# Last pair of heads by halves of the tokens, float16 pairs in the feed-forward, and part of the last adds and of the second norm on other engines

## The chip, the cores and the metric

The kernel runs on one core of one Trainium2 chip. The metric is the device time in microseconds (us); the median of several runs is compared. The core's engines are TensorE (matmuls, results in PSUM), VectorE, ScalarE and GpSimd (GpSimd reaches SBUF only) and SyncE, which issues the DMAs. Each engine works through its own queue in order and waits on semaphores.

## What is computed

One pre-norm transformer layer on 1024 tokens of width 512, in float32: 32 heads of width 128 with causal softmax, then a feed-forward of three 512x512 matrices of signs.

```python
x = x + attn(layernorm(x))        # q, k, v per head; scores * 192**-0.5; causal softmax; probs @ v; @ wo
h = relu(s0 * (layernorm(x) @ sign(k0))) * 2
h = relu(s1 * (ei(h) @ sign(k1))) * 2     # ei: the last 102 of 512 columns times -4
x = x + s2 * (ei(h) @ sign(k2))
```

## The kernel before

Every float32 product is made from pairs: an operand is split into a high and a low half (float16), and a product takes the three matmuls hi*hi, hi*lo, lo*hi (`halves`, `chain`). The splits are made on ScalarE (high) and on GpSimd or VectorE (low = value - high). In the feed-forward the signs are exact, so a product takes two matmuls (high, low), there with operands of type float32r.

Work goes by pairs of heads (GH = 2, heads 30 and 31 are the last). No loop sets the order: for each engine one string gives its steps in order (`TENSOR_ORDERS`, `SCALAR_ORDERS`, `VECTOR_ORDERS`, `SYNC_ORDERS`, `POOL_ORDERS`), in three parts: start, a steady part repeated 13 times, and the tail. A step is written name, number, @head. Those that matter here:

- TensorE: x1 to x7 (products for q and k of a head), u1 to u7 (for v of a pair), s0 to s7 (scores of token tile n against tiles 0 to n, 128 to 1024 columns), pv0 and pv1 (probabilities times values for tokens 0 to 511 and 512 to 1023), o0 to o7 (output projection of a token tile), add (column sum for a bound), turn8 to turn15 (transposes of the second norm's tiles 0 to 7), f0 to f23 (chains of the feed-forward, eight matmuls each, in the order of `FFN_CHAINS`: four of layer 0 on tokens 0 to 511, four of layer 1, four of layer 0 on tokens 512 to 1023, and so on).
- VectorE: m (mask and maximum of a score row), l (low half of its exponentials), a and b (gather x and u products), o (add a projected tile to the residual `res`, scaled by 1/sum), sc, sco, un (small instructions on bounds), stat, scale, rest, apply (second norm), nlo, fl (low halves of its transposes and of the hidden layers), fy (last add).
- ScalarE: e (exponential), h (its high half), pv (copy of pv from PSUM to `attn32`), ah (its high half), qk, vh, nhi, fh (other high halves), r, ro (scaling of weights), root (square root of the norm).
- GpSimd: w, s, v steps (sums and halves of weights), qk, vl, al (low halves of q and k, v, and pv), wo (halves of the output weights), fw (signs of the feed-forward from bytes).
- SyncE: t (DMA transpose of a probability row), tv (of v), l (loads), st (stores).

What sets the order around the change: score rows have two PSUM buffers (`psS`), so s(n) waits for the l of the row two before it; four PSUM banks (`psC`) serve all other products, by a string `BANKS`, and a step waits until the step before it in its bank has been read (`bank_free`); probability rows have four buffers. `attn` is one buffer: ah of the next half waits for the four o of the half before. In the tail the rows of head 30 run from 0 to 7, then those of head 31; pv1@31 needs the DMA transposes of rows 4 to 7 of head 31. Then the residual's tiles 0 to 3 have been added, their norm is taken (`norm_stats`, `norm_scale`, `norm_root`, `norm_rest`, `norm_apply`), and turn8 follows pv1@31; tiles 4 to 7 follow behind o4@31 to o7@31 while the first feed-forward chains run. `ffn_hi` makes two ScalarE passes per chain (relu in float32 at line 847, and its high half at line 849), `ffn_lo` the difference at line 1124.

## Time and profile before

| | us |
|---|---|
| median of 3 runs | 1075.13 (1074.17 to 1075.86) |
| the profiled execution | 1074.26 |
| its span in the trace | 1072.4 |
| TensorE busy | 1050.2 (98%) |
| VectorE / ScalarE / GpSimd busy | 883.6 / 735.2 / 849.1 |

The profile is one execution. Rows of "busy by stretch" give for a stretch each engine's busy us and number of instructions, then TensorE's granted clock as a share of 2.4 GHz. Rows in order of time give start, length, engine, line, operation, output and input, shapes, count, and in brackets the idle time ahead and what released it. Matmuls overlap in the pipeline, so the start of the next group, not the listed length, ends a group.

### The profile page before, as it was taken

Reading aid. Unit: us, or ns where it says so; the run is one execution under the profiler, and the core shown is the slowest. Engines: PE = TensorE matmul, PEld = TensorE weight load, DVE = VectorE, ACT = ScalarE, POOL = GpSimd, SP = SyncE. Lnnn points to the kernel's source line nnn. Section 1 sums busy time; section 2 is a strip of 40 time slices with the busy share of each in tenths; the row PEclk is TensorE's granted clock in tenths of the full one; section 3 lists DMA queues with packets and bytes.
Section 4 is the critical chain, followed back from the end, with each engine's and each line's share of the span. In section 5 each row is a group of like instructions: output and inputs, shape, how many; then the busy total and the mean of one; then the engine's idle time right before and its main releaser. Section 6 shows DMA issues by size and latency. Waiting matters only on the chain.

```text
span 1072.4 us, 18172 instructions
## 1 busy us (share of the span) xinstructions
PE 1050.2 (98%) x5590; PEld 544.9 (51%) x5590; DVE 883.6 (82%) x1735; ACT 735.2 (69%) x1401; POOL 849.1 (79%) x883
## 2 busy tenths in 40 slices
...
GB/s 197 72 109 82 167 89 168 103 135 143 103 157 91 159 110 149 119 126 153 89 150 114 157 101 136 157 76 174 87 167 106 135 144 106 144 95 155 80 1 79
DMA packets 426176, 130.98 MB, mean 122 GB/s; under 512 B 369248, under 2 KB 419936, under 8 KB 426080
## 3 DMA queue, kind: packets, MB, share of 16 engines
...
q8 instruction: 46, 0.75, 0.3%
...
## 4 chain that ended last, share of the span: by engine, by line
PE 87%; DVE 8%; issue 3%; ACT 1%; DMA 1%; POOL 0%; SPq 0%; DVEq 0%; POOLq 0%; ACTq 0%
PE psC L1202 57%; PE psS L1202 17%; PE psC L1376 12%; DVE p L1095 2%; DVE xn L995 1%; DVE rinv L1105 1%; DMA pT<-p 1%; DVE res L1115 1%; DVE psS L1088 0%; PE psS L1415 0%; DVE xb L982 0%; DVE bound L1056 0%; ACT psS L809 0%; DVE rowinv L1102 0%; DVE xb L965 0%
## 5 line engine op out<-in xcount | busy, mean ns | idle before, releaser
L1202 PE MATMUL psC<-xb,wqk 128*128 128x512 f16 (+1 forms) x1404 | 310.3, 372 | 0.8 <-DVE xb L965 0.8
L809 ACT ACTIVATE psS<-psS,negmax 128x128 f32<-128x128 f32 (+7 forms) x256 | 181.9, 710 | 139.3 <-DVE negmax L1088 138.8
L1088 DVE CUSTOM_DVE_ANT_0 psS<-psS,mask,undo_qk 128x128 f32<-128x128 f32 (+7 forms) x256 | 208.0, 821 | 76.0 <-PE psS L1202 75.9
L1202 PE MATMUL psS<-qkT 128*128 128x512 f16 (+3 forms) x1152 | 225.6, 326 | 5.2 <-DVE p L1095 5.1
L1202 PEld LDWEIGHTS psC<-xb,wqk 128*128 128x128 f16 x1404 | 134.9, 98 | 142.8 <-issue 0.9
L1202 PE MATMUL psC<-wos,attn 128*128 128x512 f16 x768 | 195.6, 381 | 5.4 <-POOL attn L628 4.6
L1376 PE MATMUL psC<-pT,v 128*128 128x512 f16 (+3 forms) x1152 | 197.6, 326 | 2.6 <-DMA pT<-p 2.6
L1095 DVE SCALAR_TENSOR_TENSOR p<-psS,p 128x128 f16<-128x128 f32 (+7 forms) x256 | 190.3, 751 | 8.8 <-ACT p L817 8.3
L1115 DVE SCALAR_TENSOR_TENSOR res<-psC,rinv,res 128x512 f32<-128x512 f32 x256 | 184.5, 745 | 11.0 <-PE psC L1202 8.7
L817 ACT ACTIVATE p<-psS 128x128 f16<-128x128 f32 (+7 forms) x256 | 163.6, 646 | 11.5
L1202 PEld LDWEIGHTS psS<-qkT 128*128 128x128 f16 x1152 | 107.0, 98 | 118.3 <-issue 11.1
L1376 PEld LDWEIGHTS psC<-pT,v 128*128 128x128 f16 x1152 | 108.9, 98 | 96.3 <-DVE res L1115 2.1
L1202 PE MATMUL psC<-xb,wuv 128*128 128x512 f16 x630 | 150.1, 379 | 0.2 <-DVE res L1115 0.2
L609 POOL TENSOR_TENSOR qkT<-qk,qkT 128x512 f16<-128x512 f32 x120 | 138.2, 1158 | 10.0 <-ACT qkT L795 8.9
L500 POOL TENSOR_TENSOR wqk<-raw,wqk 128x512 f16<-128x512 f32 x124 | 128.8, 1039 | 16.2 <-ACT wqk L783 6.7
L494 POOL TENSOR_TENSOR wqk<-raw,one 128x512 f16<-128x512 f32 x122 | 115.9, 950 | 25.5 <-ACT raw L763 20.7
L795 ACT ACTIVATE qkT<-qk 128x512 f16<-128x512 f32 x120 | 73.6, 624 | 71.0 <-DVE qk L995 41.8
L1202 PEld LDWEIGHTS psC<-wos,attn 128*128 128x128 f16 x768 | 71.3, 98 | 78.4 <-issue 7.4
L628 POOL TENSOR_TENSOR attn<-attn 128x512 f16<-128x512 f32 x64 | 74.1, 1158 | 46.3 <-ACT attn L836 46.3
L995 DVE SCALAR_TENSOR_TENSOR qk<-psC,qk 128x512 f32<-128x512 f32 x120 | 97.4, 821 | 9.4 <-PE psC L1202 7.3
L1202 PEld LDWEIGHTS psC<-xb,wuv 128*128 128x128 f16 x630 | 60.7, 98 | 70.2 <-DVE res L1115 1.4
L763 ACT ACTIVATE raw<-raw,bound 128x1024 f32<-128x1024 f32 x64 | 73.3, 1146 | 33.0 <-DVE bound L1059 33.0
...
## 6 DMA issues: line engine op xcount, KB each, us to landing
...
pT<-p SPq DMA_TRANSPOSE x256, 3.5
...
v<-vT SPq DMA_TRANSPOSE x60, 3.4
...
```

Source lines behind the costliest of these rows:

```text
L494: nc.gpsimd.tensor_tensor(hi, src, one[:, :].to_broadcast([P, src.shape[1]]), ALU.mult) \
L500: nc.gpsimd.tensor_tensor(lo, src, hi, ALU.subtract).then_inc(lo_sem, 1)
L609: nc.gpsimd.tensor_tensor(lo, qk32[:, AT[n], :], hi, ALU.subtract).then_inc(qk_lo_done[n], 1)
L628: nc.gpsimd.tensor_tensor(attn[:, LO, :], attn32[:, c, :], attn[:, HI, :], ALU.subtract) \
L809: nc.scalar.activation(row, row, ACT.Exp, bias=negmax[:, n:n + 1], scale=-1.0, accum_out=rowsum[:, h % 2, n:n + 1]) \
L817: nc.scalar.activation(parts_of(n)[:, :, HI, :], psS[:, n % 2, 0:(n + 1) * P].rearrange("p (k s) -> p k s", s=P), ACT.Copy, scale=UP).then ...
L995: nc.vector.scalar_tensor_tensor(to, product, OUT_DOWN, base32, ALU.mult, ALU.add).then_inc(ready[n], 1)
L1088: nc.vector.tensor_tensor_reduce(row, row, mask[:, S - width:S], undo_qk[:, h % 2:h % 2 + 1], 3e38, ALU.add, ALU.min, negmax[:, n:n + 1]). ...
L1095: nc.vector.scalar_tensor_tensor(parts[:, :, LO, :], psS[:, n % 2, 0:(n + 1) * P].rearrange("p (k s) -> p k s", s=P), UP, parts[:, :, HI, ...
L1115: nc.vector.scalar_tensor_tensor(res[:, t, :], psC[:, BANK["o", h, t], :], rinv[:, t:t + 1], res[:, t, :], ALU.mult, ALU.add).then_inc(add ...
L1202: last = nc.tensor.matmul(out_ap, w, x, start=k == 0, stop=k == len(terms) - 1)
L1376: last = nc.tensor.matmul(o, a, b, start=(kt == 0 and k == 0), stop=(kt == count - 1 and k == 2))
```

## The change

- The last pair is worked by halves of the tokens: rows 0 to 3 of heads 30 and 31, then rows 4 to 7 of both (`half_at`, `row_at` number them so), so tokens 0 to 511 are through both heads before the second half's pv.
- For the last pair the copy to `attn32` goes: ScalarE takes the high half from PSUM, VectorE the low half (`attention_lo`, al on VectorE).
- Twelve of the last pair's sixteen residual adds (`LATE`: tiles 0 to 3 of both heads, tiles 4 to 7 of head 30) become a scaled copy on ScalarE (ok) and an add on GpSimd (oa), through three buffers.
- The second norm's root is computed on VectorE by three refinement steps from a bit pattern (`norm_refine`), and the norm of tiles 0 to 3 is applied on GpSimd. Its transposes tr8 to tr11 use the four `psC` banks.
- The feed-forward's operands become float16; the scales move into the signs and into the last add, so `ffn_hi` is one ScalarE pass and `ffn_lo` reads PSUM. Layers 1 and 2 begin with six of eight matmuls (fp) ahead of the last hidden block.
- The tail's orders and banks are new; the start and the steady part keep theirs, with other waits around `invert_sums`.

The new tail orders (cut) and the core of the diff; the strings stand in the order TensorE, ScalarE, VectorE, SyncE, GpSimd:

```diff
+    x4@29 x5@29 u1@30 s6@28 s7@28 x6@29 add0@30 x7@29 pv1@27 o0@27 s0@29 s1@29 u2@30 pv0@28 s2@29 s3@29 o1@27
+    o2@27 o3@27 x1@30 s4@29 s5@29 add0@31 pv1@28 s6@29 s7@29 x2@30 x3@30 x4@30 x5@30 x6@30 add2@28 x7@30 o4@27
+    o5@27 x1@31 o6@27 o7@27 u3@30 x2@31 s0@30 s1@30 pv0@29 x3@31 x4@31 x5@31 s2@30 s3@30 x6@31 x7@31 o0@28 o1@28
+    o2@28 o3@28 pv1@29 o4@28 s0@31 s1@31 o5@28 o6@28 u4@30 o7@28 s2@31 s3@31 u5@30 u6@30 u7@30 s4@30 s5@30 o0@29
+    o1@29 o2@29 o3@29 s6@30 s7@30 add2@30 o4@29 o5@29 o6@29 pv0@30 o7@29 s4@31 s5@31 pv0@31 o0@30 o1@30 o2@30
+    o3@30 s6@31 s7@31 o0@31 o1@31 o2@31 o3@31 pv1@30 o4@30 o5@30 o6@30 o7@30 pv1@31 tr8@30 tr9@30 tr10@30
+    tr11@30 o4@31 o5@31 o6@31 o7@31 f0@30 f1@30 f2@30 f3@30 fp4@30 f4@30 f5@30 turn12@30 turn13@30 turn14@30
+    turn15@30 f6@30 f7@30 f8@30 f9@30 f10@30 f11@30 fp12@30 f12@30 f13@30 fp14@30 f14@30 f15@30 f16@30 f17@30
+    f18@30 f19@30 fp20@30 f20@30 f21@30 f22@30 f23@30""")
...
+    h0@30 h1@30 e2@30 e3@30 pv0@29 qk2@31 h2@30 qk0@31 h3@30 ah1@28 pv1@29 e0@31 e1@31 h0@31 h1@31 ah0@29 e2@31
+    e3@31 h2@31 h3@31 vh3@30 e4@30 h4@30 e5@30 h5@30 vh2@30 ah1@29 vh1@30 mo0@30 e6@30 qk1@31 qk3@31 e7@30 h6@30
+    h7@30 ah0@30 ro0@30 e4@31 e5@31 h4@31 ok0@30 h5@31 ah0@31 ok1@30 ok2@30 ok3@30 e6@31 ok0@31 h6@31 e7@31
+    h7@31 ok1@31 ok2@31 ok3@31 ah1@30 ok4@30 ok5@30 ok6@30 ok7@30 ah1@31 nhi8@30 nhi9@30 nhi10@30 nhi11@30
+    fh0@30 fh1@30 fh2@30 fh3@30 fh4@30 nhi12@30 nhi13@30 nhi14@30 nhi15@30 fh5@30 fh6@30 fh7@30 fh8@30 fh9@30
...
+    l1@30 a2@31 a3@31 a4@31 a5@31 m2@30 m3@30 a6@31 a7@31 o0@28 o1@28 l2@30 l3@30 o2@28 o3@28 o4@28 m0@31 m1@31
+    o5@28 o6@28 l0@31 l1@31 b4@30 o7@28 m2@31 m3@31 b5@30 l2@31 l3@31 b6@30 b7@30 m4@30 m5@30 o0@29 l4@30 o1@29
+    o2@29 l5@30 m6@30 o3@29 m7@30 sco0@30 o4@29 un0@30 o5@29 o6@29 l6@30 l7@30 al0@30 m4@31 m5@31 o7@29 inv0@30
+    l4@31 l5@31 al0@31 m6@31 inv0@31 m7@31 l6@31 inv1@30 l7@31 stat8@30 stat9@30 al1@30 stat10@30 stat11@30
+    scale2@30 rest2@30 inv1@31 al1@31 nlo8@30 nlo9@30 nlo10@30 nlo11@30 o4@31 o5@31 o6@31 o7@31 stat12@30
+    stat13@30 stat14@30 stat15@30 scale3@30 fl0@30 fl1@30 fl2@30 fl3@30 rest3@30 apply12@30 apply13@30
+    apply14@30 apply15@30 nlo12@30 fl4@30 nlo13@30 nlo14@30 nlo15@30 fl5@30 fl6@30 fl7@30 fl8@30 fl9@30 fl10@30
+    fl11@30 fy0@30 fl12@30 fl13@30 fl14@30 fl15@30 fy1@30 fy2@30 fy3@30 fy4@30 fy5@30 fy6@30 fy7@30""")
...
+    lqk0@30 t4@28 t5@28 lqk0@31 t6@28 t7@28 lo0@28 tv1@28 t0@29 tv3@28 t1@29 tv2@28 t2@29 t3@29 t4@29 lk0@30
+    t5@29 t6@29 t7@29 t0@30 t1@30 t2@30 t3@30 tv0@30 lk2@30 t0@31 lk1@30 t1@31 lo0@30 t2@31 t3@31 t4@30 t5@30
+    tv2@30 t6@30 t7@30 t4@31 tv1@30 t5@31 tv3@30 t6@31 t7@31 st0@30 st1@30 st2@30 st3@30 st4@30 st5@30 st6@30
...
+    qk0@30 wqk0@31 sa0@31 sb0@31 qk2@30 sq0@31 qk1@30 vl0@30 qk3@30 wo0@28 al0@28 al1@28 qk2@31 qk0@31 wo0@29
+    al0@29 al1@29 vl2@30 vl1@30 qk3@31 qk1@31 wo0@30 vl3@30 wo0@31 oa0@30 oa1@30 oa2@30 oa3@30 oa0@31 fw0@30
+    oa1@31 oa2@31 oa3@31 oa4@30 apply8@30 apply9@30 apply10@30 apply11@30 oa5@30 oa6@30 oa7@30 fw1@30 fw2@30""")
...
+IN_TWO = [k for k, (layer, n) in enumerate(FFN_CHAINS) if layer and n % 4 == 0]
...
+def half_at(h, c):
+
+    return GH * h + c if h < LAST_PAIR else GH * LAST_PAIR + 2 * c + h % GH
+
+
+def row_at(h, n):
+
+    return 4 * half_at(h, n // 4) + n % 4
+
+
+LATE = 12
+
+
+def is_late(h, t):
+
+    return h >= LAST_PAIR and row_at(h, t) < 8 * LAST_PAIR + LATE
...
-        w_all = sb("w_all", [P, 3, DC, D], F32R)
-
-        with nc.sbuf_tensor("xb", [P, 8, 2, 2, CH], F16) as xb, nc.sbuf_tensor("pT", [P, 2, BLOCKS, P], F16) as pT:
-            pass
+        w_all = sb("w_all", [P, 3, DC, D], F16)
...
+        x2T, h1T = ([xb[:, 4 * n + 2 * k:4 * n + 2 * k + 2, :, :, :].rearrange("p w a d s -> p w (a d) s") for k in range(NC)]
+                    for n in range(2))
...
+            def add_late(h, t):
+
+                k = row_at(h, t) - NT * LAST_PAIR
+                pool.wait_ge(late_scaled, k + 1)
+                if h == LAST_PAIR:
+                    pool.wait_ge(added, added_at(h - 1, t) + 1)
+                else:
+                    pool.wait_ge(added_late, row_at(h - 1, t) - NT * LAST_PAIR + 1)
+                nc.gpsimd.tensor_tensor(res[:, t, :], res[:, t, :], scaled_out[:, k % 3 * CH:(k % 3 + 1) * CH], ALU.add) \
+                    .then_inc(added_late, 1)
+
+            def norm_apply(n):
+
+                t = n % NT
+                pool.wait_ge(norm_ready, 1)
+                nc.gpsimd.tensor_scalar(xn[:, t, :], res[:, t, :], mv[:, t, 0:1], nrm[:, 4, t:t + 1],
+                                        ALU.subtract, ALU.mult).then_inc(xn_early, 1)
...
             def attention_hi(h, c):
-                act.wait_ge(pv_kept, 2 * h + c + 1)
-                wait(act, done["o"], 8 * h + 4 * c)
-                nc.scalar.activation(attn[:, HI, :], attn32[:, c, :], ACT.Copy) \
+                at = half_at(h, c)
+                wait(act, done["o"], 4 * at)
+                if h < LAST_PAIR:
+                    act.wait_ge(pv_kept, at + 1)
+                    src, scale = attn32[:, at % 2, :], 1.0
+                else:
+                    act.wait_ge(done["pv"], at + 1)
+                    src, scale = psC[:, BANK["pv", h, c], :], PV_DOWN
+                nc.scalar.activation(attn[:, HI, :], src, ACT.Copy, scale=scale) \
                     .then_inc(hi_done["pv"], 1)
+
+            def scale_output(h, t):
+
+                k = row_at(h, t) - NT * LAST_PAIR
+                act.wait_ge(done["o"], row_at(h, t) + 1)
+                act.wait_ge(rinv_done, LAST_PAIR + k // 4 + 1)
+                act.wait_ge(done["x"], 7 * (H - 2))
+                wait(act, added_late, k - 2)
+                nc.scalar.activation(scaled_out[:, k % 3 * CH:(k % 3 + 1) * CH], psC[:, BANK["o", h, t], :], ACT.Copy,
+                                     scale=rinv[:, h % 2, t:t + 1]).then_inc(late_scaled, 1)
 
...
-                act.wait_ge(scl_ready, 1)
-                if m >= 4:
-                    act.wait_ge(h_lo, m - 3)
-                nc.scalar.activation(relu[:, m % 4, :], psC[:, bank, :], ACT.Relu,
-                                     scale=scl2[:, layer:layer + 1]).then_inc(relu_done, 1)
-                nc.scalar.activation((h1T, h2T)[layer][c][:, HI, do, :], psC[:, bank, :],
-                                     ACT.Relu, scale=scl2[:, layer:layer + 1]).then_inc(h_hi, 1)
+                nc.scalar.activation((h1T, h2T)[layer][c][:, HI, do, :], psC[:, bank, :], ACT.Relu).then_inc(h_hi, 1)
...
+            def norm_refine(b):
+
+                ve, y, square, half = (nrm[:, k, :] for k in (0, 4, 3, 5))
+                dve.wait_ge(ve_done, b + 1)
+                wait(dve, xn_early, 4 * (b - NC))
+                link(nc.vector.tensor_scalar(y.bitcast(U32), ve.bitcast(U32), -0.5, 1597463007.0, ALU.mult, ALU.add))
+                for step in range(3):
+                    up = X2_UP if step == 2 else 1.0
+                    link(nc.vector.tensor_tensor(square, y, y, ALU.mult))
+                    link(nc.vector.scalar_tensor_tensor(half, square, -0.5 * up, ve, ALU.mult, ALU.mult))
+                    if step < 2:
+                        link(nc.vector.scalar_tensor_tensor(y, half, 1.5, y, ALU.add, ALU.mult))
+                nc.vector.scalar_tensor_tensor(y, half, 1.5 * X2_UP, y, ALU.add, ALU.mult).then_inc(norm_ready, 1)
+                dve.wait_ge(norm_ready, b - NC + 1)
...
+            def attention_lo(h, c):
+
+                dve.wait_ge(hi_done["pv"], half_at(h, c) + 1)
+                nc.vector.scalar_tensor_tensor(attn[:, LO, :], psC[:, BANK["pv", h, c], :], PV_DOWN, attn[:, HI, :],
+                                               ALU.mult, ALU.subtract).then_inc(lo_done["pv"], 1)
...
-                nc.vector.tensor_tensor(hT[:, LO, do, :], relu[:, m % 4, :], hT[:, HI, do, :].bitcast(F32),
-                                        ALU.subtract).then_inc(h_lo, 1)
+                nc.vector.scalar_tensor_tensor(hT[:, LO, do, :], psC[:, bank, :], 0.0, hT[:, HI, do, :],
+                                               ALU.max, ALU.subtract).then_inc(h_lo, 1)
...
-                nc.vector.tensor_scalar_mul(scl2[:, :], scl[:, :], 2.0).then_inc(scl_ready, 1)
+                link(nc.vector.tensor_scalar(above[:, :], scl[:, :], 0.0, None, ALU.is_gt))
+                link(nc.vector.scalar_tensor_tensor(minus[:, :], scl[:, :], 0.0, above[:, :], ALU.is_lt, ALU.subtract))
+                link(nc.vector.scalar_tensor_tensor(sized[:, :], scl[:, :], 8.0, minus[:, :], ALU.mult, ALU.mult))
+                nc.vector.scalar_tensor_tensor(y_scale[:, :], sized[:, 0:1], sized[:, 1:2], scl[:, 2:3], ALU.mult, ALU.mult) \
+                    .then_inc(scl_ready, 1)
+                nc.vector.tensor_scalar_mul(slope0[:, :], minus[:, 0:1], -2.0).then_inc(scl_ready, 1)
...
+                span = {None: (0, 8), 0: (0, 6), 1: (6, 8)}[part]
+                for i in range(*span):
+                    last = nc.tensor.matmul(psC[:, bank, :], *terms[i], start=i == 0, stop=i == 7)
+                if part != 0:
+                    last.then_inc(f_done, 1)
```

## Rows read from the trace of the kernel before

**Rows 1.** Busy by stretch: PE, PEld, DVE, ACT, POOL, granted clock, DMA share, GB/s
```profile
100.00:900.00 800.00, 795.52 (x4176) 390.44 (x4174) 670.45 (x1310) 563.93 (x1077) 706.39 (x729) 1.00 0.68 129
...
1007.00:1008.00 1.00, 1.00 (x4) 0.35 (x3) 0.18 (x1) 0.00 (x0) 1.00 (x3) 0.50 1.15 214
...
1012.00:1013.00 1.00, 0.82 (x4) 0.42 (x5) 1.00 (x2) 0.00 (x0) 0.00 (x0) 1.00 0.08 16
```
**Rows 2.** TensorE in order of time, the tail
```profile
970.92 6.64 PE L1202 MATMUL psC<-xb,wqk 128*128 128x512 f16 x30
977.39 2.75 PE L1202 MATMUL psC<-wos,attn 128*128 128x512 f16 x12
...
987.19 4.38 PE L1376 MATMUL psC<-pT,v 128*128 128x512 f16 x24 [1.06 <-DMA pT<-p]
...
997.42 2.59 PE L1202 MATMUL psS<-qkT 128*128 128x512 f16 x12
...
1006.28 4.31 PE L1202 MATMUL psC<-wos,attn 128*128 128x512 f16 x12 [3.67 <-POOL attn L628]
1012.18 4.38 PE L1376 MATMUL psC<-pT,v 128*128 128x512 f16 x24 [1.59 <-DMA pT<-p]
1016.39 1.92 PE L1215 MATMUL psS<-ident,xn 128*128 128x128 f32 x16
1019.24 2.75 PE L1202 MATMUL psC<-wos,attn 128*128 128x512 f16 x12 [0.93 <-POOL attn L628]
1022.23 7.55 PE L1202 MATMUL psC<-x2T,w_all 128*128 128x512 f32 x32 [0.24 <-DVE res L1115]
1030.61 2.03 PE L1215 MATMUL psS<-ident,xn 128*128 128x128 f32 x16 [0.83 <-DVE xn L953]
```
**Rows 3.** The chain that ended last, in order of time: start, us, what
```profile
1006.99 4.79 DMA pT<-p
...
1032.63 36.55 PE psC L1202 x160
```
**Rows 4.** Groups by line and shape, VectorE, from 900 us on: busy, mean ns
```profile
L1115 DVE SCALAR_TENSOR_TENSOR res<-psC,rinv,res 128x512 f32<-128x512 f32 x44 | 31.3, 744 | 2.0 <-PE psC L1202 1.7
...
L1088 DVE CUSTOM_DVE_ANT_0 psS<-psS,mask,undo_qk 128x1024 f32<-128x1024 f32 x4 | 5.2, 1290 | 0.7 <-PE psS L1202 0.6
...
L1095 DVE SCALAR_TENSOR_TENSOR p<-psS,p 128x1024 f16<-128x1024 f32 x4 | 4.9, 1215 | 0.0
...
L1088 DVE CUSTOM_DVE_ANT_0 psS<-psS,mask,undo_qk 128x640 f32<-128x640 f32 x4 | 3.6, 889 | 2.2 <-PE psS L1202 2.2
...
L1095 DVE SCALAR_TENSOR_TENSOR p<-psS,p 128x640 f16<-128x640 f32 x4 | 3.3, 820 | 0.9 <-ACT p L817 0.9
```
**Rows 5.** VectorE in order of time, the second norm's first half
```profile
1011.31 2.46 DVE L923 BATCH_NORM_STATS2 stats<-res 128x6 f32<-128x512 f32 x4
...
1014.74 0.16 DVE L942 TENSOR_TENSOR nrm<-nrm 128x4 f32<-128x4 f32 x1
...
1015.54 1.92 DVE L953 TENSOR_SCALAR xn<-res,mv,nrm 128x512 f32<-128x512 f32 x4
```
**Rows 6.** ScalarE in order of time, last score rows and first feed-forward chain
```profile
1001.53 1.09 ACT L809 ACTIVATE psS<-psS,negmax 128x1024 f32<-128x1024 f32 x1
...
1003.24 1.81 ACT L817 ACTIVATE p<-psS 128x896 f16<-128x896 f32 x2
...
1024.38 0.69 ACT L847 ACTIVATE p<-psC,scl 128x512 f32<-128x512 f32 x1 [4.58 <-PE psC L1202]
```
**Rows 7.** GpSimd: two lines (min/median/max ns), then two rows in order of time
```profile
L536 POOL TENSOR_TENSOR raw<-raw x30: 719/726/730, 70.5 to 959.1; 128x256 f32<-128x256 f32 x30
L628 POOL TENSOR_TENSOR attn<-attn x64: 1149/1157/1166, 64.7 to 1017.9; 128x512 f16<-128x512 f32 x64
...
1006.11 2.37 POOL L646 TENSOR_SCALAR w_all<-raw 128x512 fp32r<-128x512 uint8 x4
...
1019.08 6.02 POOL L646 TENSOR_SCALAR w_all<-raw,slope,base 128x512 fp32r<-128x512 uint8 x8
```

More of the change, by code:

```diff
@@ L98 @@
-    m5@30 o6@28 o7@28 l4@30 l5@30 m6@30 m7@30 a3@31 a4@31 l6@30 a5@31 a6@31 a7@31 o0@29 o1@29 l7@30 o2@29 o3@29
-    m0@31 m1@31 o4@29 sco0@30 l0@31 l1@31 m2@31 m3@31 o5@29 l2@31 l3@31 o6@29 un0@30 o7@29 m4@31 m5@31 o0@30
-    o1@30 l4@31 l5@31 o2@30 o3@30 m6@31 m7@31 o4@30 o5@30 o6@30 o7@30 l6@31 l7@31 o0@31 o1@31 o2@31 o3@31
-    stat8@30 stat9@30 stat10@30 stat11@30 scale2@30 rest2@30 apply8@30 apply9@30 apply10@30 apply11@30 nlo8@30
-    nlo9@30 nlo10@30 nlo11@30 o4@31 o5@31 o6@31 o7@31 stat12@30 stat13@30 stat14@30 stat15@30 fl0@30 scale3@30
@@ L103 @@
-    fl1@30 rest3@30 fl2@30 apply12@30 apply13@30 apply14@30 apply15@30 fl3@30 nlo12@30 nlo13@30 nlo14@30
-    nlo15@30 fl4@30 fl5@30 fl6@30 fl7@30 fl8@30 fl9@30 fl10@30 fl11@30 fy0@30 fl12@30 fy1@30 fl13@30 fl14@30
-    fl15@30 fy2@30 fy3@30 fy4@30 fy5@30 fy6@30 fy7@30""")
+    m5@28 o7@26 a4@29 l4@28 l5@28 a5@29 m6@28 m7@28 a6@29 a7@29 l6@28 sc0@30 l7@28 m0@29 m1@29 o0@27 l0@29 l1@29
+    b2@30 m2@29 m3@29 o1@27 o2@27 l2@29 l3@29 o3@27 m4@29 m5@29 two0@30 l4@29 l5@29 m6@29 m7@29 a2@30 sc0@31
+    a3@30 a4@30 a5@30 sco0@28 a6@30 l6@29 un0@28 o4@27 a7@30 o5@27 o6@27 o7@27 l7@29 m0@30 b3@30 m1@30 l0@30
```

251 lines of the change are left out of this document (145 added, 106 removed).

## The prediction, made before the change was run

> **What bounds the kernel now.** I read four views in this order. First the busy times by stretch: from 100 to 900 us TensorE works 795.5 of 800 us at the full clock [rows 1]. There only less TensorE work can help, and the change leaves the orders of the steady loop as they are; the waits of `invert_sums` that it rewrites are on a VectorE that TensorE does not wait for. So whatever happens, happens after 900 us. Second, TensorE in order of time over the tail [rows 2]: it waits 1.06 us at 987.2, 3.67 ahead of 1006.3, 1.59 ahead of 1012.2, 0.93 at 1019.2, 0.24 at 1022.2 and 0.83 at 1030.6. After the wait of 3.67 us the granted clock is 0.50, its lower level of 1.2 GHz [rows 1], and the twelve matmuls of 1006.28 take 4.31 us where twelve of the same shape take 2.75 at 977.39 [rows 2]: 1.56 us more. Third, the chain: it runs through the last score rows of head 31 (maximum, exponential, halves, DMA transpose), then through the feed-forward, all TensorE [rows 3]. Fourth, durations on VectorE, ScalarE and GpSimd [rows 4 to 7]. In all some 9.9 us of the tail are waits or half clock, and 160 of the 192 feed-forward matmuls take 36.55 us, 0.2284 each [rows 3], where thirty float16 ones of the same shape take 6.47 (970.92 to 977.39), 0.2157 each [rows 2].
>
> I cut the tail at two points. T is the end of s7@31 on TensorE; before, 997.42 + 2.59 = 1000.0. V is the end of pv1@31, where the transposes of the second norm can start; before, 1016.39 [rows 2]. Times such as T+6 or V+9 are us behind these points, worked out by laying each queue's instructions behind each other in the written order, each not before what it waits for, with 0.05 for a semaphore.
>
> **Up to T.** Ahead of T the new order has the same TensorE work but for pv1@30, which goes behind it (1016.39 - 1012.18 = 4.21). With no wait T would be 1000.0 - 1.06 - 4.21 = 994.7. I followed the five queues from s6@29 on. Until s4@30 every wait is met in time. Then VectorE is full: from the end of l3@31 up to l6@30 it has b6 and b7 (1.2), the maxima of rows 4 to 7 of head 30 (four between 0.89 and 1.29, 4.4), the low parts of rows 4 to 6 (0.82 to 1.1, 2.9 less overlaps of 0.08 each), seven adds of head 29 at 0.67 to 0.74 (4.9) and the small instructions of sco0 and un0 (0.75): about 13.8 us [rows 4]. TensorE has 11.7 us of work up to s4@31, which needs l6@30 because score rows have two PSUM buffers. So it waits 2.1 to 2.3 us, in part already at s7@30. s5@31 waits 0.3 for l7@30 and o3@30 0.35 for its bank, which ok0@30 on ScalarE frees. Sum 2.9, T = 997.6. Bounds: nothing, if adds slip into gaps of TensorE, to 5.5, if some twenty-five VectorE instructions each take 0.1 longer. SyncE is no bound: tv3@30 stands ahead of t6@31 and t7@31 and waits for vl3@30, which GpSimd reaches behind wo0@30, but by my count 4.8 us before SyncE does. `split_scales` puts seven small instructions (0.2 each [rows 5]) in place of one ahead of l4@29; s6@29 waits for that, with 0.6 us to spare, and 0.4 is lost if that is gone.
>
> **From T to V.** The row chain: m6, behind al0@31, ends at T+0.35, the inversion of sums at T+0.85, m7 at T+2.1; ScalarE does e6, ok0@31, h6, e7, h7 (1.09 for the longest e with 0.1 for its sum, 0.9 for h [rows 6], 0.69 for ok) from T+0.4 on and ends at T+4.8; l7 ends at T+6.05. From there it takes 0.1 to the issue, 4.79 for the DMA transpose and 0.4 to TensorE's start, which was 1012.18 [rows 2, 3]; t6 was issued 2.2 us earlier. That gives pv1@31 at T+11.35; before it was T+12.2. The other chain: TensorE has only o0 to o3@31 (2.6), pv1@30 (4.2) and o4 to o7@30 (2.6) in between. o4@30 needs al1@30, which stands on VectorE behind stat9, which waits for oa1@31 on GpSimd. GpSimd has run oa0@30 to oa0@31, then fw0 (2.37 [rows 7]), then oa1@31. An add of 512 float32 on GpSimd is not in the trace: 1.16 (512 columns with a float16 result) to 1.45 (twice the 0.73 of 256 float32 columns) [rows 7]; I take 1.3, since twice 0.73 counts the start-up twice. A scaled copy from PSUM on ScalarE I take as the 0.69 of `ffn_hi` [rows 6]. Then oa1@31 ends at T+7.7, stat9 (0.62 [rows 5]) at 8.35, al1@30 at 9.1; TensorE waits 2.3 us behind pv1@30, runs o4 to o7@30 until T+11.7, and goes on with pv1@31 at once. With 1.16 per add it is T+11.35, with 1.45 T+12.2. So V = T + 11.7 + 4.21 = T+15.9 (15.6 to 16.4); before it was T+16.4, but with 4.21 us of TensorE work less in between. V = 1013.5.
>
> The Trainium skill speaks against the adds on GpSimd: by "GPSIMD Engine Reference", section 4.1 Engine selection, elementwise work with two inputs belongs on VectorE and is about twice as slow on GpSimd. Twice the 0.744 of VectorE's add [rows 4] would be an estimated 1.49 per add and V = T+16.5, so 0.6 later than in my sum; the trace's 1.16 against 0.74 bears out a smaller ratio.
>
> **Second norm, first half.** stat10, stat11, scale2 and rest2 (ten small steps of 0.2 [rows 5], where five and a trip to ScalarE stood) end at T+13.5. The four norm applications on GpSimd lie between 0.77 (a tensor_scalar with two scalar columns) and 1.16 each [rows 7]; with 1.16 they end at T+18.2. TensorE gets to tr11 at V+1.5 = T+17.4, so it may wait 0.8 there, which the next step hides: o4 to o7@31 each wait for the PSUM bank of one tr, so for its low half on VectorE (0.6 each), and these end at V+3.9 anyway. f0 starts at V+4.7. Before, turn8 to f0 took 1022.23 - 1016.39 = 5.84 [rows 2]. In place of two ScalarE copies and a GpSimd difference (2.85 from V to the start of o4@31 at 1019.24) one ScalarE copy and one VectorE difference stand there, 0.69 + 0.75, and the transposes hide them.
>
> **Feed-forward.** f0 to f3 (32 x 0.2157 = 6.9) end at V+11.6. VectorE has the four adds (to V+6.6), four stats (2.46, to 9.1), scale3 (0.6), then fl0 to fl3, of which fl3 ends at 13.05, as f3 and its ScalarE copy set it; then rest3 (2.0) and the first norm application (V+15.65). TensorE does fp4 at 11.8, f4 at 13.1 and f5 to 15.3, and waits 0.35 for turn12; turn15 ends at V+17.55. Then 144 matmuls without a wait, since ScalarE and VectorE now need 0.69 + 0.75 per chain of 1.73: 31.1 us. TensorE ends at V+48.6; before, 1032.63 + 36.55 - 1016.39 = 52.8 [rows 2, 3]. Of these 4.2 us, 192 x 0.0127 = 2.4 are the float16 rate and 1.8 are waits and order. The weights' last parts, fw1 and fw2, move on GpSimd behind oa5 to oa7@30; fw1 would be done 2 us before f4 and fw2 later than it was, but 10 us before f12. The float16 rate is bounded by 0 and 2.4 us, and I take the row of the same shape. The final add and its store stay at 1072.4 - 1069.18 = 3.2 us. The table load that goes away with the root was beside an idle ScalarE: nothing.
>
> **Sum.** 997.6 + 15.9 + 48.6 + 3.2 = 1065.3, against a span of 1072.4: 7.1 less. The profiled execution took 1074.26, 0.87 under the median of the runs, 1075.13. Forecast 1068.0.
>
> **Rivals.** (1) VectorE costs more before T than I count: waits of 5.5 in place of 2.9 give 1070.6; for it speaks that VectorE has hardly a gap there for 20 us, against it that rows taken from a busy stretch already hold its delays. (2) Fewer waits: 0 to 1.5 before T and 1.16 per add give 1064.8 to 1066.3. (3) The clock: TensorE waits a little at five places, 2.3 us the longest. If it falls once, as after 3.67 us, that is 1.56 more, 1069.6; at each of five, 7.8, 1075.8, which is no change. Against it: it stayed at 1.00 after the wait of 1.59 [rows 1]. By "TensorE: Matmul & The Clock Gate", section "A second HAM failure mode: psum-queue depth-cycling", the Trainium skill has the clock swing between its levels where TensorE idles briefly between groups; the tail of before did not show that at waits of under 1.6. (4) Slower: GpSimd becomes the bound at tr8 to tr11. Nine adds, fw0 and four norm applications in a row stand ahead of tr11, 18.7 us in my count, and the cover is used up by the 0.8 us above. Each 0.1 us more per instruction puts 1.3 us on the end; from 0.55 more (adds of 1.85) the whole gain is gone. At 2.0 each (0.7 more for nine adds, 0.84 for four applications: 9.7) the time is 1077.7. For it: no float32 add of that size is in the trace and VectorE is busy beside it; against it: all 64 differences of `attention_lo` lie within 1.149 to 1.166 [rows 7], whatever VectorE did. (5) The float16 pairs run no faster: plus 2.4, 1070.4.
>
> **How the numbers follow.** Forecast 0.50 (1066.5 to 1069.5), (1) 0.18, (2) 0.12, (3) 0.09, (4) 0.07, (5) 0.04. About 0.2%, 2.1 us, is what a measurement of this kernel tells from no change. Under 1073.0 lie the forecast, (2), (5), most of (1) and of (3): 0.87; (4) is slower, 0.07; the rest 0.06. From 1064.8 to 1072.0 some 0.82 of the cases are held: the low end is (2), the high end is (1) with a fallen clock.
>
> **What would show it.** T near 997.6 with waits at s7@30 and s4@31 released by VectorE's low parts; a wait of about 2 us behind pv1@30 released by al1@30; pv1@31 near 1009.3; V to TensorE's end 48.6 with 0.216 per matmul; full clock throughout. It is wrong if TensorE waits ahead of tr8 for GpSimd, if a half-clock stretch appears, or if another queue's first instruction blocks (ok on ScalarE ahead of e6, h6).

## The result, and the profile after

The changed kernel takes 1077.84 us (median of eleven runs, 1076.77 to 1078.59), the kernel before 1074.98 in the same sessions (eleven runs). The ratio is 1.0028, 95% interval 1.0019 to 1.0036: slower by 0.3%, where 1068.0 was forecast. The profiled execution took 1077.84 with a span of 1076.0, against 1074.26 and 1072.4 before.

TensorE in order of time, the changed kernel; these lines answer to [rows 2]. Columns: start, duration (us), engine, line, operation, tiles, shape, count, and in brackets the idle time ahead and what ended it.

```profile
984.72 1.47 PE L1328 MATMUL psS<-qkT 128*128 128x512 f16 x6 [0.87 <-DVE p L1194]
...
991.67 2.19 PE L1328 MATMUL psS<-qkT 128*128 128x512 f16 x12 [1.24 <-DVE p L1194]
...
998.26 2.59 PE L1328 MATMUL psS<-qkT 128*128 128x512 f16 x12
...
1003.28 4.38 PE L1514 MATMUL psC<-pT,v 128*128 128x512 f16 x24
1010.35 4.44 PE L1328 MATMUL psC<-wos,attn 128*128 128x512 f16 x12 [2.69 <-DVE attn L1228]
1014.63 4.38 PE L1514 MATMUL psC<-pT,v 128*128 128x512 f16 x24
1018.85 0.61 PE L1347 MATMUL psC<-ident,xn 128*128 128x128 f32 x4
1019.93 0.63 PE L1347 MATMUL psC<-ident,xn 128*128 128x128 f32 x4 [0.48 <-POOL xn L698]
1021.99 0.63 PE L1347 MATMUL psC<-ident,xn 128*128 128x128 f32 x4 [1.43 <-POOL xn L698]
1024.04 0.81 PE L1347 MATMUL psC<-ident,xn 128*128 128x128 f32 x4 [1.43 <-POOL xn L698]
1024.64 4.30 PE L1328 MATMUL psC<-wuv,attn 128*128 128x512 f16 x12
1028.78 3.40 PE L1551 MATMUL psC<-xb,w_all 128*128 128x512 f16 x15
```

T, the end of s7@31, is at 998.26 + 2.59 = 1000.85 where 997.6 was forecast. V, the start of tr8, is at 1018.85: T+18.0, forecast T+15.9. The feed-forward's first matmul f0 starts at 1028.78: V+9.9, forecast V+4.7. The three misses are 3.25, 2.1 and 5.2. Ahead of tr9 to tr11 TensorE waits for the tile that GpSimd writes, 0.48 + 1.43 + 1.43. Twice, at 1010.35 and at 1024.64, twelve matmuls take 4.4 and 4.3 us in place of the 2.75 of [rows 2].

Busy time by stretch in the changed kernel (PE, PEld, DVE, ACT, POOL, then the granted clock) shows why, as [rows 1] did once in the kernel before:

```profile
1011.00:1012.00 1.00, 1.00 (x4) 0.31 (x3) 0.64 (x2) 0.47 (x1) 0.33 (x1) 0.50 0.15 29
1025.00:1026.00 1.00, 1.00 (x4) 0.38 (x3) 0.48 (x1) 0.48 (x1) 1.00 (x2) 0.50 0.00 0
```

The granted clock is 0.50 (1.2 GHz) behind the wait of 2.69 us and behind the three waits ahead of tr9 to tr11.

GpSimd in order of time, the changed kernel; this answers to [rows 7]:

```profile
1004.64 3.02 POOL L709 TENSOR_SCALAR w_all<-raw,slope,minus 128x512 f16<-128x512 uint8 x4
1007.62 3.72 POOL L691 TENSOR_TENSOR res<-res,wqk 128x512 f32<-128x512 f32 x3
1012.29 1.26 POOL L691 TENSOR_TENSOR res<-res,wqk 128x512 f32<-128x512 f32 x1 [0.96 <-ACT wqk L920]
1015.66 8.24 POOL L698 TENSOR_SCALAR xn<-res,mv,nrm 128x512 f32<-128x512 f32 x4 [2.10 <-DVE nrm L1030]
```

An add takes 1.24 to 1.26 (1.3 was taken), a norm application 8.24 / 4 = 2.06 (1.16 was taken). The applications also begin late, at T+14.8, as the root ends at T+14.7 (forecast T+13.5). The small step ahead of it (variance plus a constant), VectorE in the same kernel, took 1.21 where 0.2 was taken:

```profile
1012.37 1.21 DVE L1016 TENSOR_SCALAR nrm<-mv 128x4 f32<-128x4 f32 x1
```

It ends at 1013.58, and GpSimd's add of tile 4 beside it at 1012.29 + 1.26 = 1013.55.

The chain of waits of the changed kernel has the part that came as forecast (start, duration), to be held against the 36.55 for 160 of [rows 3]:

```profile
1041.72 31.09 PE psC L1551 x144
```

31.09 / 144 = 0.2159 per matmul. From f0 to this row it is 12.94 us, where 12.85 was forecast.

VectorE around `split_scales` (two in the order strings) in the changed kernel, in order of time, and GpSimd beside it:

```profile
929.84 0.89 DVE L1252 SCALAR_TENSOR_TENSOR sized<-scl,minus 128x3 f32<-128x3 f32 x1
930.76 1.20 DVE L1253 SCALAR_TENSOR_TENSOR y_scale<-sized,scl 128x1 f32<-128x1 f32 x1
...
931.94 1.14 DVE L1257 TENSOR_SCALAR slope<-slope,minus 128x4 f32<-128x4 f32 x1
```
```profile
929.66 1.05 POOL L534 TENSOR_TENSOR wqk<-raw,one 128x512 f16<-128x512 f32 x1
930.79 1.15 POOL L540 TENSOR_TENSOR wqk<-raw,wqk 128x512 f16<-128x512 f32 x1
931.90 1.16 POOL L672 TENSOR_TENSOR attn<-attn 128x512 f16<-128x512 f32 x1
```

An instruction on one to three columns takes 1.20 us, and its end, 930.76 + 1.20 = 931.96, is the end of GpSimd's instruction beside it, 930.79 + 1.15 = 931.94. The row before ends at 930.73, GpSimd's at 930.71; L1257 ends at 933.08, GpSimd's at 933.06. The seven instructions take 4.4 us, and s6@29 waits 1.89 for VectorE behind them.

### The profile page after: what moved, and what is told of

It reads as the page before. It is cut to its first block, busy times and chain, and to the rows that moved or that the text cites. A ratio compares the mean times of both kernels' runs of the same rounds, so it can differ in the third digit from the quotient of the medians.

```text
span 1076.0 us, 18176 instructions
## 1 busy us (share of the span) xinstructions
PE 1051.2 (98%) x5590; PEld 528.8 (49%) x5590; DVE 885.5 (82%) x1743; ACT 728.1 (68%) x1390; POOL 868.0 (81%) x895
## 4 chain that ended last, share of the span: by engine, by line
PE 84%; DVE 9%; issue 3%; POOL 2%; ACT 1%; DVEq 0%; POOLq 0%; ACTq 0%
PE psC L1328 53%; PE psS L1328 17%; PE psC L1514 10%; PE psC L1551 4%; DVE xn L1094 2%; DVE p L1194 2%; DVE rinv L1209 1%; POOL res L691 1%; POOL xn L698 1%; PE psS L1557 0%; DVE res L1222 0%; DVE psS L1187 0%; ACT psS L876 0%; DVE stats L1006 0%; DVE xb L1081 0%
## 5 line engine op out<-in xcount | busy, mean ns | idle before, releaser
L1328 PE MATMUL psC<-wos,attn 128*128 128x512 f16 x744 | 190.9, 382 | 4.2 <-DVE attn L1228 2.7
L1222 DVE SCALAR_TENSOR_TENSOR res<-psC,rinv,res 128x512 f32<-128x512 f32 x244 | 176.4, 745 | 12.8 <-PE psC L1328 10.4
L1328 PEld LDWEIGHTS psC<-wos,attn 128*128 128x128 f16 x744 | 69.0, 98 | 75.0 <-issue 5.1
L672 POOL TENSOR_TENSOR attn<-attn 128x512 f16<-128x512 f32 x60 | 69.5, 1159 | 37.0 <-ACT attn L910 37.0
```

What stands on the lines that cost most here:

```text
L1222: nc.vector.scalar_tensor_tensor(res[:, t, :], psC[:, BANK["o", h, t], :], rinv[:, h % 2, t:t + 1], res[:, t, :], ALU.mult, ALU.add).then_ ...
L1328: last = nc.tensor.matmul(out_ap, w, x, start=k == 0, stop=k == len(terms) - 1)
```

## Experiments

The first theory (A): three things cost time one behind the other, namely `split_scales` held up by GpSimd, al1@30 behind statistics that wait for GpSimd's adds, and GpSimd's applications; the clock falls behind each longer wait. Each of the four kernels below undoes one of them. Rivals: the cost lies elsewhere (VectorE full, low halves, ScalarE), or the waits simply add up. Each time below is the median of its own session, with the kernel before at 1074.51 to 1075.30 in them: a difference between medians of two sessions is good to some 0.8 us, and the ratio beside it is the surer number.

### One thing undone at a time

The applications of tiles 0 to 3 back on VectorE (steps of the written orders):

```diff
-POOL: oa4@30 apply8@30 apply9@30 apply10@30 apply11@30 oa5@30
+POOL: oa4@30 oa5@30
-VECTOR: rest2@30 inv1@31
+VECTOR: rest2@30 apply8@30 apply9@30 apply10@30 apply11@30 inv1@31
```

> The norms of tiles 0 to 3 of the second norm are applied on VectorE again; all else is the changed kernel. Theory A (GpSimd's 2.06 us per application set tr9 to tr11, and the idle TensorE then ran o4 to o7 of head 31 at half clock): the four applications take about 0.5 each on VectorE and are done by 1017.6, before pv1@31 ends at 1018.85; the waits of 0.48 and twice 1.43 ahead of tr9 to tr11 go, the twelve matmuls after them take 2.75 in place of 4.30, f0 starts near 1023.6 in place of 1028.78, and the time is about 1072.6, 5.2 less. If VectorE's applications are held up by GpSimd's adds beside them to 1.25 each, still 4.5 less. Rival (the low halves of the transposed tiles on VectorE and the clock set f0, GpSimd only happens to end last): the waits move to VectorE's tile xb and the time falls by 1 or less.

Measured: 1077.63 us, ratio to the kernel before 1.0034 (1.0021 to 1.0047). Nothing was won, and the rival's waits for the tile xb are not there either. VectorE in order of time, this kernel:

```profile
1012.41 1.11 DVE L1017 TENSOR_TENSOR nrm<-nrm 128x4 f32<-128x4 f32 x1
1013.56 1.24 DVE L1018 SCALAR_TENSOR_TENSOR nrm<-nrm 128x4 f32<-128x4 f32 x1
1014.83 1.19 DVE L1020 SCALAR_TENSOR_TENSOR nrm<-nrm 128x4 f32<-128x4 f32 x1
1016.05 1.19 DVE L1017 TENSOR_TENSOR nrm<-nrm 128x4 f32<-128x4 f32 x1
...
1019.58 3.73 DVE L1044 TENSOR_SCALAR xn<-res,mv,nrm 128x512 f32<-128x512 f32 x4
```
```profile
1012.23 5.00 POOL L691 TENSOR_TENSOR res<-res,wqk 128x512 f32<-128x512 f32 x4 [1.26 <-ACT wqk L911]
1017.21 6.74 POOL L702 TENSOR_SCALAR w_all<-raw,slope,base 128x512 f16<-128x512 uint8 x8
```

In the changed kernel GpSimd stood still from 1013.55 to 1015.66, waiting for the root, and the root's steps took 0.16 or 0.17 each. Here it goes on with its adds and then with the weights' conversions (L702). Four steps of the root take 1.11 to 1.24 beside the adds, the applications 0.93 each beside the conversions (0.48 in [rows 5]), and tr8 waits 2.28 us for VectorE. So theory A was incomplete: taking the applications off GpSimd brought its other work beside VectorE's root and applications.

`split_scales` at the kernel's start, where GpSimd has nothing to do:

```diff
-VECTOR, end: m5@29 two0@30 l4@29
+VECTOR, end: m5@29 l4@29
-VECTOR, start: apply7@0 nlo4@0
+VECTOR, start: apply7@0 two0@30 nlo4@0
```

> split_scales is moved on VectorE from ahead of l4@29 to the kernel's start, behind apply7 of the first norm (about 26.4 us), where GpSimd runs nothing; nothing else changes. Theory A (the seven small instructions took 4.4 us because those that read two SBUF operands or a pointer ended only with the GpSimd instruction beside them): at the new place they take 0.15 to 0.21 each, 1.3 in all; s6@29 waits no more (1.89 in the changed kernel), and the time falls by 1.2 to 1.9, as up to 0.65 of the 1.3 is not covered by VectorE's idle time at 26.4. Rival B (they are slow by themselves, through their chain of semaphores): again 4.4, the start is late by 3 or so, and the time falls by nothing or rises. Rival C (VectorE is full from 930 to 1000 anyway): the wait at s6@29 goes and turns up again at s7@30 and s4@31, and the time falls by less than 0.5.

Measured: 1075.25, ratio 1.0002 (0.9993 to 1.0011), 2.6 less than the changed kernel. VectorE in order of time, this kernel:

```profile
26.79 0.16 DVE L1252 SCALAR_TENSOR_TENSOR sized<-scl,minus 128x3 f32<-128x3 f32 x1
26.99 0.22 DVE L1253 SCALAR_TENSOR_TENSOR y_scale<-sized,scl 128x1 f32<-128x1 f32 x1
```

The same seven instructions take 0.15 to 0.22 each; s7@31 starts its run at 996.08 (998.26 in the changed kernel), and no wait has grown by more than 0.02. Rivals B and C fall. The 2.6 is more than the 1.2 to 1.9 expected: 2.2 of it lie before s7@31. In the profiled execution of this kernel (1073.77) the twelve matmuls ahead of f0 ran at full speed as well, 1.55 us less, though the waits for GpSimd were still 0.15 + 1.43 + 1.43. Its eleven times lie in two groups, 1073.4 to 1073.8 (three, with the profiled one) and 1074.7 to 1075.6 (eight, with the median); that the clock makes the two is likely from the 1.55 us, but one profile does not show it.

al1@30 ahead of the statistics on VectorE:

```diff
-VECTOR: l7@31 stat8@30 stat9@30 al1@30 stat10@30
+VECTOR: l7@31 al1@30 stat8@30 stat9@30 stat10@30
```

> al1@30, the low half of the second token half of head 30's attention, is put ahead of stat8 to stat11 on VectorE; nothing else changes. The wait of 2.69 ahead of o4 to o7 of head 30 falls to about 1.5, as ScalarE's high half ends at 1008.4. Theory A (what comes later on GpSimd sets the start of f0, whose applications begin with norm_ready at 1015.6 either way): pv1@31 ends 1 to 2.8 earlier, tr8 to tr11 wait that much longer for GpSimd, f0 stays near 1028.8, and the time is within 0.5 of the changed kernel's. Rival D (waits of TensorE simply add up): the time falls by 1.1, or by 2.8 if the half clock after the wait goes too.

Measured: 1077.43, ratio 1.0022 (1.0013 to 1.0032). TensorE in order of time, this kernel:

```profile
1009.24 2.75 PE L1328 MATMUL psC<-wos,attn 128*128 128x512 f16 x12 [1.57 <-DVE attn L1228]
1011.98 4.38 PE L1514 MATMUL psC<-pT,v 128*128 128x512 f16 x24
1016.90 0.63 PE L1347 MATMUL psC<-ident,xn 128*128 128x128 f32 x4 [0.54 <-POOL xn L698]
...
1028.96 3.40 PE L1551 MATMUL psC<-xb,w_all 128*128 128x512 f16 x15
```

GpSimd, the same kernel:

```profile
1014.68 8.24 POOL L698 TENSOR_SCALAR xn<-res,mv,nrm 128x512 f32<-128x512 f32 x4 [2.10 <-DVE nrm L1030]
```

pv1@31 starts 2.65 us earlier, at full clock, and f0 0.18 later. Of the 2.65, the waits for GpSimd, now 0.54 and three of 1.42 to 1.43, take up 1.67: tr11 starts at 1023.06 in place of 1024.04. The clock, which falls before tr11 here (its twelve matmuls take 5.18 in place of 4.30), takes up the rest. So the saving is hidden, as theory A had it, and rival D falls. But theory A had the applications start where they did; they start 0.98 earlier, since the step at L1016 took 0.21 in place of 1.21, and in this execution the clock used that up.

fw0 into GpSimd's idle stretch:

```diff
-POOL: al0@29 al1@29
+POOL: al0@29 fw0@30 al1@29
-POOL: oa0@31 fw0@30 oa1@31
+POOL: oa0@31 oa1@31
```

> fw0, the four weight conversions of the first feed-forward layer, is moved on GpSimd from between the late adds into its idle stretch of 7.9 us ahead of al1@29 (976 to 984); nothing else changes. Theory A: the adds of head 31 come 3.0 earlier, stat9 to stat11 no longer wait for GpSimd (0.98 and 0.53), the norm's scale is ready about 1.4 earlier, GpSimd's applications and with them f0 too: the time falls by 1.2 to 2.0. Rival E (a conversion beside VectorE's last score rows holds those up as the adds do, or ScalarE's scaled tiles set the adds): less than 0.5, with new waits of TensorE for VectorE between 976 and 1001.

Measured: 1076.43, ratio 1.0020 (1.0011 to 1.0029), 1.4 less than the changed kernel by the medians and 0.9 by the ratios, whose intervals overlap. GpSimd in order of time, this kernel:

```profile
1014.35 8.24 POOL L698 TENSOR_SCALAR xn<-res,mv,nrm 128x512 f32<-128x512 f32 x4 [2.11 <-DVE nrm L1030]
```

The applications start at 1014.35 in place of 1015.66, as theory A had it, and TensorE has no new wait between 976 and 1001, so rival E falls. In the profiled execution f0 gains only 0.6, since the clock falls during the waits for them, earlier than in the changed kernel: the twelve matmuls take 4.73.

### What GpSimd's form costs, and what it holds up

The theory was now A2: VectorE instructions of certain forms end only with the GpSimd instruction beside them. It was measured by itself, behind the changed kernel's last add (first price alone, then VectorE's forms beside 40 adds and beside 16 applications):

```diff
+GpSimd, two times each: tensor_scalar(pout, pin, base, slope, subtract, mult)
+                        tensor_scalar(pout, pin, slope, base, mult, add)
+                        tensor_scalar(pout, pin, 2.0, -1.0, mult, add)
+                        tensor_tensor(pout, pin, pin, add)
```

> The changed kernel with measurements behind its last residual add, so that its own time means nothing. First GpSimd alone on 128x512, two times each: subtract and multiply by pointer scalars in float32 (the form of the norm's application), multiply and add by pointers in float32, the same with immediates, multiply and add by pointers into float16, and an add of two tensors. Then VectorE's small forms beside 40 such adds, and again beside 16 such applications. Theory A2: the application takes 2.0 with VectorE idle too; beside the adds VectorE's 128x4 product of two SBUF tensors and its forms with a pointer scalar end with a GpSimd instruction and take up to 1.25, while the 128x4 form with immediates and the one that reads PSUM keep 0.15 and 0.69; the same beside the applications, up to 2.06. Rival H (the application cost 2.06 because VectorE worked beside it): about 0.8 to 1.2 alone. Rival I (any VectorE instruction waits for GpSimd): all five forms take up to 1.25.

GpSimd alone, in order of time, this kernel:

```profile
1072.22 2.07 POOL L784 TENSOR_SCALAR pout<-pin,base,slope 128x512 f32<-128x512 f32 x1
1074.40 0.77 POOL L785 TENSOR_SCALAR pout<-pin,slope,base 128x512 f32<-128x512 f32 x1
1075.25 0.62 POOL L786 TENSOR_SCALAR pout<-pin 128x512 f32<-128x512 f32 x1
...
1076.82 1.04 POOL L788 TENSOR_TENSOR pout<-pin 128x512 f32<-128x512 f32 x1
```

Subtract, then multiply, costs 2.07 with VectorE idle; multiply, then add, on the same tile costs 0.77. Rival H falls: the 2.06 of the application is the price of its form. VectorE's forms in order of time, the second of four rounds beside the adds, then two rows beside the applications:

```profile
1087.99 0.17 DVE L1360 TENSOR_SCALAR vout<-slope 128x4 f32<-128x4 f32 x1
1088.19 0.16 DVE L1361 TENSOR_TENSOR vout<-slope,base 128x4 f32<-128x4 f32 x1
1088.39 0.90 DVE L1362 TENSOR_SCALAR vout<-slope,minus 128x4 f32<-128x4 f32 x1
1089.33 1.34 DVE L1363 TENSOR_SCALAR vout<-pin,minus 128x512 f32<-128x512 f32 x1
1090.70 0.69 DVE L1364 SCALAR_TENSOR_TENSOR vout<-psC,pin 128x512 f32<-128x512 f32 x1
...
1135.60 0.58 DVE L1360 TENSOR_SCALAR vout<-slope 128x4 f32<-128x4 f32 x1
...
1136.69 0.55 DVE L1363 TENSOR_SCALAR vout<-pin,minus 128x512 f32<-128x512 f32 x1
```

Beside the adds (44.88 us for 40, 1.12 each) the form that reads PSUM keeps 0.69, while the pointer forms are held to 0.90 and 1.34. The product of two SBUF operands took 0.90 in the first round and 0.16 in the other three (at 1088.19 one add had ended, at 1088.12, and the next began at 1088.20), so being held seems to depend on when an instruction arrives, too. For the small form with immediates the rounds decide nothing: it came ahead of the first add or 0.13 to 0.14 us before the end of one, and took 0.17, but L1016 of the changed kernel, which adds an immediate, took 1.21. So rival I falls for the adds, by the form that reads PSUM. Beside the applications no form took more than 0.69, where up to 2.06 was expected, but there the form with immediates took 0.58. What is held, and for how long, also depends on GpSimd's instruction, and that part was not settled.

### Both repairs of the applications

First: on VectorE, as in e1_apply_dve, with GpSimd kept from its adds of tiles 5 to 7 until they are done.

```diff
 def add_late(h, t):
     pool.wait_ge(late_scaled, k + 1)
+    if h == LAST_PAIR and t == 5:
+        pool.wait_ge(xn_early, 4)
```

> The four norm applications on VectorE, as in e1_apply_dve, and GpSimd does not begin the adds of tiles 5 to 7 of head 30 until these four are done; nothing else. Theory A2 (a VectorE instruction on two operands in SBUF ends only with the GpSimd instruction beside it, so in e1_apply_dve the root's steps took 1.1 to 1.24 each beside the adds and gave back what the applications had gained): with GpSimd waiting, the ten steps of the root take 0.16 to 0.17 each, the four applications about 0.5 each and are done by about 1017.5; tr8 to tr11 follow pv1@31 with no wait over 0.3, f0 starts near 1023.6, and the time is about 1072.7, 5 below the changed kernel. Rival F (the root's steps are slow beside any work, or the applications on VectorE delay al1@31): the time stays within 1 of e1_apply_dve's 1077.6.

Measured: 1072.74, ratio 0.9974 (0.9964 to 0.9984); rival F falls. One step of the root is still held (1.11, beside the add of tile 4), the others take 0.16, the four applications 1.92 together. TensorE in order of time, this kernel:

```profile
1018.41 1.48 PE L1341 MATMUL psC<-ident,xn 128*128 128x128 f32 x12
1020.12 0.66 PE L1341 MATMUL psC<-ident,xn 128*128 128x128 f32 x4 [0.23 <-DVE attn L1222]
1020.72 2.76 PE L1322 MATMUL psC<-wuv,attn 128*128 128x512 f16 x12
1023.32 8.87 PE L1545 MATMUL psC<-xb,w_all 128*128 128x512 f16 x39
```

A wait of GpSimd, added, takes 4.9 us off e1_apply_dve. f0 starts at V+4.9.

Second: on GpSimd, in the cheap form, and the adds where they were (names shortened; b is -mean times a).

```diff
-nc.gpsimd.tensor_scalar(xn, res, mean, a, ALU.subtract, ALU.mult)
+nc.vector.scalar_tensor_tensor(b, mean, -1.0, a, ALU.mult, ALU.mult)
+nc.gpsimd.tensor_scalar(xn, res, a, b, ALU.mult, ALU.add)
```

> The four norm applications stay on GpSimd, but as x times a plus b (multiply, then add, both by pointer scalars) in place of subtract, then multiply; VectorE makes b = -mean times a with one more 128x4 instruction of 0.2. Theory A3 (the price of that form alone made GpSimd the bound: 2.07 against 0.77 in p2_forms): the four take 3.1 in place of 8.24, from 1015.9 to 1019.0; tr8 to tr11 start at 1018.85 and wait no more than 0.3 each, the twelve matmuls behind them run at full clock, f0 starts near 1023.6, and the time is about 1072.6, 5.2 below the changed kernel and level with e6_apply_hold. Rival J (any use of GpSimd beside VectorE's and ScalarE's work here costs as much): waits of about 1.4 at tr9 to tr11 again, and at most 1 below the changed kernel.

Measured: 1072.43, ratio 0.9973 (0.9964 to 0.9982), level with e6_apply_hold; rival J falls. GpSimd in order of time, this kernel:

```profile
1015.48 3.02 POOL L698 TENSOR_SCALAR xn<-res,nrm 128x512 f32<-128x512 f32 x4 [1.89 <-DVE nrm L1032]
```

0.755 per application, and f0 at 1023.42. The form of one instruction was worth 5.4 us against the changed kernel, more than the whole of its loss.

### All together

Both repairs with `split_scales` at the start, al1@30 first and fw0 in the gap:

> e6_apply_hold with split_scales at the start, al1@30 ahead of stat8, and fw0 in GpSimd's idle stretch. Theory A2: the savings no longer hide one another, since no engine that ends later is left: 5.2 for the applications, 2.2 for split_scales, 2.2 to 2.7 for al1@30 and its clock; f0 starts at 1019 to 1020 and the time is 1067.5 to 1069.5, below both kernels. Rival G (something not seen yet ends with f0, such as al1@31's bank under tr11 or ScalarE's scaled tiles): 1071 or more.

> e7_multadd with split_scales at the start, al1@30 ahead of stat8, and fw0 in GpSimd's idle stretch; no hold on GpSimd's adds. Theory A3: as e5_all, where VectorE made the applications, 1067.3 to 1068.7. Rival K (the applications on GpSimd end later than VectorE's would, as the root is now ready before pv1@31 ends by less): tr10 and tr11 wait for GpSimd and the time is 1069 to 1070.5.

Measured: e5_all 1068.09, ratio 0.9933 (0.9920 to 0.9945); e8_all_multadd 1067.76, ratio 0.9937 (0.9925 to 0.9950). Both beat both kernels. TensorE in order of time, e8_all_multadd:

```profile
1013.26 1.48 PE L1352 MATMUL psC<-ident,xn 128*128 128x128 f32 x12
...
1018.17 10.82 PE L1556 MATMUL psC<-xb,w_all 128*128 128x512 f16 x48
```

The savings that hid one another now count. Against e7_multadd, s7@31 starts 2.65 earlier (997.98 to 995.33), by `split_scales` and some 0.3 of the first warm-up matmuls; from there f0 comes after 22.84 us in place of 25.44. These 2.6 are a wait of 1.57 in place of 2.69 ahead of o4@30, and the full clock behind it. al1@30 and fw0, worth 0.4 and 1.4 alone, had each brought pv1@31 forward by as much (2.65 and 2.68); what the second of them adds to the first was not run apart. No stretch of the tail is at half clock, and f0 stands at V+4.9. The two are level with each other; rivals G and K fall.

## Why the prediction was wrong, step by step

**"The four norm applications on GpSimd lie between 0.77 (a tensor_scalar with two scalar columns) and 1.16 each [rows 7]."** They took 2.06. The row behind the 0.77 of [rows 7] is multiply and add; the new instruction is subtract and multiply, and the same engine wants 2.07 for that. Shape, count of operands and engine were the row's, the operation was not, and the bound was taken as if it did not matter. This is the largest term: f0 at V+9.9 in place of V+4.7, of which 3.34 are the waits for GpSimd and 1.55 the clock behind them. With 1.16 each the four would have ended 3.6 earlier; the late root, T+14.7 in place of T+13.5, is a smaller part of the same miss. Rival 4 had named the mechanism (GpSimd the bound at tr8 to tr11, at 2.0 per application). That its time, 1077.7, is so near the measured one is luck: 6.3 of its 9.7 us come from adds of 2.0, and the adds came in at 1.25. It was given 0.07 since the evenness of `attention_lo` in [rows 7] spoke for an undisturbed GpSimd, which is true and says nothing of another form's price.

The Trainium skill, "GPSIMD Engine Reference", section 4.1 Engine selection, has operations with one input run at roughly VectorE's rate on GpSimd. VectorE's four applications took 1.92, 0.48 each, in [rows 5]; GpSimd's multiply and add (0.77) is 1.6 times that, and its subtract and multiply (2.07) 4.3 times, so for that form the trace differs, and the measurement decides.

**"The clock: TensorE waits a little at five places, 2.3 us the longest."** The forecast left it at full; it fell twice in the profiled execution, 1.69 behind al1@30 and 1.55 behind the applications. The price of a fall, 1.56, was right; rival 3 had one fall at 1069.6, and two came. That it stays up behind a wait of 1.59 held again (1.57 in e3_al1_first, 1.74 in e4_fw0_hole, the twelve at 2.75). Behind the wait of 2.69 to 2.71 it fell in each of the six profiled kernels that have it (the changed one, e1_apply_dve, e2_scales_early, e6_apply_hold, e7_multadd, p2_forms: 4.23 to 4.44 for the twelve), and the forecast had 2.3 there. The second fall is not settled by the order alone: p2_forms, which is the changed kernel up to its last add, waited 0.15 + 1.42 + 1.43 for GpSimd, kept the full clock (the twelve 2.75), and had f0 at 1026.73.

**"`split_scales` puts seven small instructions (0.2 each [rows 5]) in place of one ahead of l4@29; s6@29 waits for that, with 0.6 us to spare, and 0.4 is lost if that is gone."** They took 4.4, and 1.89 was lost. 0.2 is right where GpSimd stands still (e2_scales_early). The prices of [rows 5] came from a stretch of that kind; the place was busy. The hold was in the trace of before as well: its `invert_sums` step (L1105) took 0.23 to 1.12 us by the same meeting of ends (1.11 from 110.07, to 111.18, where a GpSimd instruction ended at 111.16), and the forecast passed over it, as a VectorE that TensorE does not wait for.

The Trainium skill, "SBUF — State Buffer", section "Who interferes with whom", says that a VectorE instruction with two inputs in SBUF contends with a GpSimd instruction that reads SBUF, that the port pair they share is an exclusive lock, and that the order of issue decides who blocks. Beside GpSimd's instructions on two tensors the trace agrees: `split_scales` ends within 0.02 us of them. Beside the applications it differs: no 128x4 instruction took more than 0.64 there, and an application takes 2.06.

**"Until s4@30 every wait is met in time", and waits of 2.9 before T.** They were 4.7 (4.0 for low parts, 0.53 for banks, 0.18 for ScalarE at o3@30). Without the 1.89 of `split_scales` that is 2.8: the 2.1 to 2.3 for s7@30 and s4@31 came in at 0.87 + 1.24, the wait at s5@31 did not come, and two small waits for banks came that had been held to be met. T is also late by 0.52 that was there before 905 us (the first warm-up matmuls took 4.64, 4.09 before; 3.89 to 4.64 in the kernels here, so not the change) and by some 0.8 of TensorE time: its busy time up to T fell by 3.39 (94.60 to 91.21), not by 4.21. Where the 0.8 went is not shown.

**T to V.** "TensorE waits 2.3 us behind pv1@30": it waited 2.69, and the adds' price of 1.3 was near enough (1.24 to 1.26). One term was overlooked: with pointer scalars fw0 takes 3.02 on GpSimd, not the 2.37 of the immediates in [rows 7] (0.77 against 0.62 in p2_forms), and oa1@31 stands behind it. The rest of the miss is the clock.

**The feed-forward.** Right: 0.2159 per matmul, 12.9 from f0 to the last part, 31.09 for the 144, V+48.9 to TensorE's end once f0 is not held (e6_apply_hold: 1018.41 to 1067.34), 48.6 forecast. Rival 5 falls. The change's gain there, some 4 us, was real; it was spent on the three misses above.
